# Attention outputs by four column blocks of 32 nodes, with the sums as a 33rd column

## The chip, the cores and the metric

The kernel runs on one Trainium2 chip, on 8 cores. Each core computes 8 of the 64 graphs with the same program and all weights; the cores exchange nothing. The metric is the device time of the slowest core, in microseconds. Before the change the median of 3 runs is 370.5 us (367.67 to 370.53).

## What is computed

A graph has 128 nodes with 384 features. Four blocks follow each other, each behind a layer norm and a ReLU, each added to the residual `x`: three layers of a directed graph convolution, two layers of a bilinear attention, and one block of attention with 12 heads of 32 features. The change is mainly about the last:

```python
q = _split_heads(input_graph @ Wq + bq)
k = _split_heads(input_graph @ Wk + bk)
v = _split_heads(input_graph @ Wv + bv)
scores = jnp.einsum('bhqd,bhkd->bhqk', q, k) / jnp.sqrt(jnp.asarray(HD, input_graph.dtype))
adj_e = adj[:, None, :, :]
scores = scores + beta * adj_e
scores = jnp.where(adj_e > 0, scores, jnp.asarray(-9000000000000000.0, scores.dtype))
probs = jax.nn.softmax(scores, axis=-1)
out = jnp.einsum('bhqk,bhkd->bhqd', probs, v)
return out.transpose(0, 2, 1, 3).reshape(input_graph.shape[0], input_graph.shape[1], D)
```

## The kernel before

Each engine has its own program, written out by hand in order, and waits on semaphores for the others. The 8 graphs of a core are two halves (`n`) of four graphs (`g`), and a layer is a step `t` per half. A product with weights is three matmuls of rounded operands (high x high, high x low, low x high: lines 118 to 120); ScalarE writes the high part of a weight or a state, VectorE the low part. Transposes, scores of the heads and outputs of the attention are plain fp32 matmuls, and each of those with fp32 operands leaves two records of load and matmul in the trace; a transpose leaves one.

The attention walks over 16 units `v`: two per graph, each with half of the heads (6 transposes of exponents of 128 x 128). Per unit the engines do this.

- TensorE (`attention`, L664 and on): at an even unit the head scores of the next graph (`head_scores`, L622), then the 6 transposes of the unit's exponents into banks 5 and 6 (`transpose_prob`, L636). Behind them, at an even unit, `outputs` of the graph before (L653): 12 matmuls, the head's value (128 nodes x 32) stationary and its transposed exponents (128 x 128) moving, four heads side by side in the four column blocks of the array, so that the result is transposed, features by nodes. At an odd unit `transpose_outputs` (L661): three transposes that bring it back. Then comes a piece of the second half's projections (`fill`, lists `FILLS_AFTER`).
- ScalarE: copies bank 5 (`take_probsT`, L839), then the exponents of unit `v` + 2 (`head_exponent`, L849), the values of the heads (`take_value`, L817).
- VectorE: adds the mask to the head scores (`take_head_scores`, L1259), copies bank 6 (L1268), copies the transposed outputs to `outT` (`take_outputs`, L1277; `outT` lies in the `raw_weights` memory). At an odd unit it finishes the graph before (`finish`): it adds up the last 16 partial sums per head (L1282), takes the reciprocal (L1285), and multiplies (L1288). For the last graph it also adds `x` (L1295).
- GpSimd: halves the exponents' rows three times by additions (`sum_heads`, L1435, L1437, L1442) and adds `x` for the other graphs (L1467).

All outputs and their transposes use bank 1: `outputs` of a graph waits until `finish` of the graph before has read it (`ring_free`), and until `outT` is free. SP stores each graph when its sum is there.

At the start TensorE first runs `keep_clock` matmuls on the identity (L438), then `first_projections`. The first product of graph 0 waits per chunk until high and low part of the weights are there (`wait_first_chunk`); `transpose_h(0, 2)` stands behind it. VectorE norms the first four graphs itself (`first_norm`, L920).

## Time and profile before

| | |
|---|---|
| median of 3 runs | 370.5 us (367.67 to 370.53) |
| profiled execution, slowest core | 366.04 us |
| its span, core 3 | 364.3 us (other cores 362.1 to 363.5) |
| TensorE (PE) busy | 354.2 us |
| VectorE (DVE) busy | 301.9 us |
| ScalarE (ACT) busy | 163.5 us |
| GpSimd (POOL) busy | 146.2 us |
| granted TensorE clock, core 3 | 0.994 in the mean |

The profile is one execution, seen from its slowest core. A row of an engine's timeline has its start, its length in us, engine, line, operation, `out<-in` and the number of instructions; in brackets stands how long the engine had been idle before, and what released it. Records of matmuls overlap, as the next begins before the one ahead has left the array: the distance from start to start tells what one costs, not its length. PEld is the load of the stationary side. In the 40 slices each digit is the busy tenths of 9.1 us.

### The profile page before, as it was taken

What the parts mean: (1) busy time and instruction counts of PE and PEld (TensorE: products, weight loads), DVE (VectorE), ACT (ScalarE), POOL (GpSimd) and SP (SyncE); (2) the same over time, 40 slices, a digit from 0 to 9 for tenths busy, and PEclk for the clock granted to TensorE, in tenths of its full rate; (3) what the DMA queues carried; (4) which work ended last, traced back from release to release, by engine and by line L of the source; (5) the groups of instructions that cost most, each with busy time, mean ns of one, the idle gap of its engine ahead of it and who ended that gap; (6) DMA issues with size and microseconds to landing.
All of it is one profiled execution on the core that took longest, in us unless ns stands there. A gap on an engine that the chain in (4) does not pass through costs nothing.

```text
span 364.3 us, 6624 instructions; the slowest of 8 cores (362.1 to 364.3 us)
## 1 busy us (share of the span) xinstructions
PE 354.2 (97%) x2264; PEld 311.4 (85%) x2264; DVE 301.9 (83%) x987; ACT 163.5 (45%) x365; POOL 146.2 (40%) x226
## 2 busy tenths in 40 slices
PE   6999999999999999999999999999999999999993
PEld 5998898898898898899789789789789789878882
DVE  4789899899978868899868699799599996549994
ACT  2533444244333243235356531434522647868990
POOL 3100780683480572690591000000000129636885
PEclk9999999999999999999999999999999999999997
DMA  7999940100200300210010004200000000001011
GB/s 184 313 273 270 135 114 3 65 0 2 66 2 13 118 1 7 72 52 2 2 55 12 0 1 130 67 2 0 2 0 0 3 0 2 1 4 43 24 45 65
DMA packets 9616, 19.55 MB, mean 54 GB/s; under 512 B 1648, under 2 KB 6640, under 8 KB 9456
## 3 DMA queue, kind: packets, MB, share of 16 engines
q1 hardware_dynamic: 9584, 19.14, 18.9%
q8 instruction: 18, 0.29, 0.3%
q14 instruction: 14, 0.11, 0.1%
HBM read 17.57 MB, written 1.57 MB: 53 GB/s over the span
## 4 chain that ended last, share of the span: by engine, by line
PE 93%; DVE 4%; DMA 1%; issue 1%; ACT 1%; SPq 0%; DVEq 0%
PE bank L118 22%; PE bank L120 21%; PE bank L119 21%; PE bank L363 5%; PE bank L433 4%; PE bank L434 4%; PE bank L555 3%; PE bank L636 3%; PE bank L402 2%; PE bank L622 2%; PE bank L653 2%; DMA features<-in_x 1%; DVE mixed L1127 1%; DVE h L1197 1%; PE bank L661 1%; PE bank L424 1%
## 5 line engine op out<-in xcount | busy, mean ns | idle before, releaser
L118 PE MATMUL bank<-weights_high,hT 128*128 128x384 f32 x288 | 101.4, 352 | 0.0
L120 PE MATMUL bank<-weights_high,hT 128*128 128x384 f32 x288 | 97.1, 337 | 0.0
L119 PE MATMUL bank<-weights_low,hT 128*128 128x384 f32 x288 | 96.7, 336 | 0.0
L118 PEld LDWEIGHTS bank<-weights_high,hT 128*128 128x128 f32 x288 | 54.3, 189 | 1.7 <-issue 0.8
L119 PEld LDWEIGHTS bank<-weights_low,hT 128*128 128x128 f32 x288 | 54.4, 189 | 0.9
L120 PEld LDWEIGHTS bank<-weights_high,hT 128*128 128x128 f32 x288 | 54.2, 188 | 0.0
L957 DVE TENSOR_TENSOR proj<-bank,directed_bias 128x384 f32<-128x384 f32 x72 | 38.9, 551 | 9.6 <-PE bank L120 9.3
L118 PE MATMUL bank<-hT,weights_high 128*128 128x512 f32 x108 | 44.2, 409 | 0.0
L120 PE MATMUL bank<-hT,weights_low 128*128 128x512 f32 x108 | 42.2, 390 | 0.0
L119 PE MATMUL bank<-hT,weights_high 128*128 128x512 f32 x108 | 42.1, 390 | 0.0
L732 ACT ACTIVATE h<-h,shift,rstd 128x384 f32<-128x384 f32 x24 | 17.0, 707 | 46.7 <-POOL shift L1377 46.7
L1418 POOL TENSOR_TENSOR std<-var,half_const 128x2 f32<-128x2 f32 x8 | 6.1, 766 | 76.4 <-DVE var L1176 76.4
L712 ACT ACTIVATE hT<-bank 128x384 fp32r<-128x384 f32 x48 | 21.3, 489 | 26.8 <-PE bank L363 26.8
L1358 POOL TENSOR_TENSOR pre_rstd<-pre_var,minus_half 128x2 f32<-128x2 f32 x14 | 10.1, 718 | 57.5 <-DVE pre_var L906 57.5
L1368 POOL TENSOR_TENSOR inv<-var,minus_half 128x1 f32<-128x1 f32 x24 | 13.5, 563 | 45.2 <-DVE var L1015 45.2
L937 DVE SCALAR_TENSOR_TENSOR hT<-bank,hT 128x384 fp32r<-128x384 f32 x48 | 24.7, 550 | 6.4 <-ACT hT L712 6.4
L849 ACT ACTIVATE scores<-scores,minus_max 128x128 f32<-128x128 f32 x96 | 30.0, 395 | 0.0
L769 ACT ACTIVATE mixed<-bank 128x512 fp32r<-128x512 f32 x24 | 14.4, 599 | 33.6 <-PE bank L120 33.6
L1384 POOL TENSOR_TENSOR h<-h,directed_beta 128x384 f32<-128x384 f32 x24 | 27.5, 1147 | 1.9
L1127 DVE TENSOR_TENSOR mixed<-bank,mixed 128x512 fp32r<-128x512 f32 x24 | 16.5, 689 | 12.3 <-ACT mixed L769 12.0
L707 ACT ACTIVATE h<-features,pre_shift,pre_rstd 128x384 f32<-128x384 f32 x28 | 18.3, 702 | 18.8 <-DVE pre_shift L932 18.6
L1259 DVE CUSTOM_DVE_ANT_0 scores<-bank,minus_edge_bias 128x128 f32<-128x128 f32 x96 | 21.4, 285 | 5.3 <-PE bank L622 5.3
(130 smaller groups left out, 754.0 us busy)
## 6 DMA issues: line engine op xcount, KB each, us to landing
raw_weights<-in_weights SPq DMA_DIRECT2D x17, 576.0 KB, 4.8
out<-features SPq DMA_DIRECT2D x8, 192.0 KB, 1.9
directed_bias<-in_directed_bias SPq DMA_DIRECT2D x1, 1152.0 KB, 15.8
features<-in_x SPq DMA_DIRECT2D x4, 192.0 KB, 4.0
features<-in_x SPq DMA_DIRECT2D x1, 768.0 KB, 11.0
raw_weights<-in_weights SPq DMA_DIRECT2D x3, 192.0 KB, 5.8
directed_bias<-in_directed_bias SPq DMA_DIRECT2D x3, 192.0 KB, 7.2
directed_gamma<-in_directed_gamma SPq DMA_DIRECT2D x1, 576.0 KB, 9.3
```

The costliest lines, as they stand in the source:

```text
L118: pe.matmul(out, left[0], right[0], start=start, stop=False)
L119: pe.matmul(out, left[0], right[1], start=False, stop=False)
L120: return pe.matmul(out, left[1], right[0], start=False, stop=stop)
L363: last = pe.transpose(hT_bank_of(t, g)[:, c * P:(c + 1) * P], h[:, t % HALVES, g, c * P:(c + 1) * P], ident[:, :])
L707: act.activation(h[:, t % HALVES, g, :], features[:, graph(t, g), :], ACT.Identity, bias=pre_shift[:, g:g + 1], scale=pre_rstd[:, g:g + 1] ...
L712: act.activation(hT[:, t % HALVES, :, 0, g, :], hT_bank_of(t, g)[:, 0:FEATS].rearrange("p (c n) -> p c n", c=CHUNKS), ACT.Relu).then_inc(h ...
L849: last = act.activation(scores[:, g % 2, k, :], scores[:, g % 2, k, :], ACT.Exp, bias=minus_max[:, g % 2, k // ROW_TILES, j:j + 1], scale= ...
L937: dve.scalar_tensor_tensor(hT[:, t % HALVES, :, 1, g, :], hT_bank_of(t, g)[:, 0:FEATS].rearrange("p (c n) -> p c n", c=CHUNKS), 0.0, hT[:, ...
L957: dve.tensor_tensor(proj[:, g, m, :], w_bank[n % MATS][:, 0:FEATS], d_bias[:, t // HALVES, m, :], ALU.add)\
L1127: dve.tensor_tensor(mixed[:, 1, out_chunk, :, side, :], mix_bank[n % 2][:, :].rearrange("p (g n) -> p g n", g=GROUP), mixed[:, 0, out_chun ...
L1259: last = dve.tensor_tensor_reduce(scores[:, g % 2, c * ROW_TILES + j, :], head_bank[j][:, c * NODES:(c + 1) * NODES], minus_edge_bias[:, g ...
L1384: pool.tensor_tensor(at, at, d_beta[:, t // HALVES, :], ALU.add)\
```

## The change

The outputs are computed with the sides exchanged. For each head, four matmuls take 32 nodes' columns of the transposed exponents as the stationary side (128 x 32), and the head's value with a 33rd column of ones as the moving side (128 x 33). The result of a column block lands on its 32 partitions, nodes by features, so no transpose of the outputs is left, and its 33rd column is the sum of the exponents, so GpSimd's `sum_heads` and VectorE's reduction go. `head_value` is 33 wide per head; VectorE writes the ones at the very start, and TensorE waits for them once.

The last graph's outputs are written in two halves, one per unit, to banks 2 and 4 instead of bank 1 (`last_outputs`, `finish_last`), and each half is finished by itself; the store waits for both.

At the start, `first_product` replaces the first product: matmuls with the high part of the weights wait only for it, those with the low part come last; the transposes of graph 2 and graph 1's score move in behind the first chunk. On VectorE `first_norm(2)` moves ahead of `split_first_low(0)`, and `pre_norm_stats(1, 0)` behind `add_scores(0)`.

```diff
-        head_value = sb("head_value", [P, HALVES, GROUP, HEADS, HEAD])
+        head_value = sb("head_value", [P, HALVES, GROUP, HEADS, WIDE])
...
+        last_bank = [head_bank[0], head_bank[2]]
...
-                        sp.wait_ge(last_y_ready, 1)
+                        sp.wait_ge(last_y_ready, SETS)
...
+            def first_product():
+
+                into, w = w_bank[0][:, 0:FEATS], [part[:, 0, :, :] for part in w_of(0)]
+                for c in range(CHUNKS):
+                    pe.wait_ge(*((first_high_done, c + 1) if c < CHUNKS - 1 else (high_done, 1)))
+                    for part in (0, 1):
+                        pe.matmul(into, hT_of(0, c, 0)[part], w[0][:, c, :], start=(c == 0 and part == 0), stop=False)
+                    if c == 0:
+                        transpose_h(0, 2)
+                        high_score(0, 1)
+                for c in range(CHUNKS):
+                    pe.wait_ge(*((first_low_done[c], 1) if c < CHUNKS - 1 else (split_done, 1)))
+                    last = pe.matmul(into, hT_of(0, c, 0)[0], w[1][:, c, :], start=False, stop=(c == CHUNKS - 1))
+                last.then_inc(proj_in_psum, 1)
...
+            def output(into, n, g, k):
+                for b in range(ROW_TILES):
+                    nodes = slice(b * BLOCK, (b + 1) * BLOCK)
+                    last = pe.matmul(into[nodes, k * WIDE:(k + 1) * WIDE], probsT[:, g % 2, k % ROW_TILES, k // ROW_TILES, nodes],
+                                     head_value[:, n, g, k, :], start=True, stop=True)
+                return last
...
-                for c in range(ROWS):
-                    for j in range(ROW_TILES):
-                        last = pe.matmul(into[j * HEAD:(j + 1) * HEAD, c * NODES:(c + 1) * NODES], head_value[:, n, g, c * ROW_TILES + j, :],
-                                         probsT[:, g % 2, j, c, :], start=True, stop=True)
-                last.then_inc(outT_in_psum, 1)
-
-            def transpose_outputs(graph_nth):
-                n, g = graph_nth // GROUP, graph_nth % GROUP
-                pe.wait_ge(outT_ready, graph_nth + 1)
-                for c in range(ROWS):
-                    last = pe.transpose(ring_of(n, f"O{g}")[:, c * P:(c + 1) * P], outT[:, c * P:(c + 1) * P], ident[:, :])
+                for k in range(HEADS):
+                    last = output(ring_of(n, f"O{g}"), n, g, k)
                 last.then_inc(out_in_psum, 1)
+
+            def last_outputs(s):
+
+                n, g = LAST_GRAPH
+                if s == 0:
+                    pe.wait_ge(head_value_ready, nth(n, g))
+                    pe.wait_ge(heads_ready, GRAPHS * ROW_TILES)
+                for part, copied in enumerate((pT_ready_act, pT_ready_dve)):
+                    pe.wait_ge(copied, (GRAPHS - 1) * SETS + s + 1)
+                    for c in range(ROWS):
+                        last = output(last_bank[s], n, g, c * ROW_TILES + s * TILES + part)
+                last.then_inc(last_in_psum, 1)
...
-                        if v % SETS == 0:
-                            outputs(v // SETS - 1)
-                        else:
-                            transpose_outputs(v // SETS - 1)
+                    if v >= SETS and v % SETS == 0:
+                        outputs(v // SETS - 1)
...
-                outputs(GRAPHS - 1)
-                transpose_outputs(GRAPHS - 1)
+                for s in range(SETS):
+                    last_outputs(s)
...
+            pe.wait_ge(ones_ready, 1)
...
-                pre_norm_stats(1, 0)
                 take_projection(0, 1, matrices=(1,))
                 add_scores(0)
+                pre_norm_stats(1, 0)
...
-                if v // SETS >= 2:
-                    dve.wait_ge(half_sums_done, v // SETS - 1)
...
+            def finish(n, g):
+
+                wide = ring_of(n, f"O{g}")[:, 0:HEADS * WIDE].rearrange("p (k n) -> p k n", k=HEADS)
+                dve.wait_ge(out_in_psum, nth(n, g))
+                dve.reciprocal(inv_sum[:, g % 2, :], wide[:, :, HEAD]).then_inc(inv_sum_done, 1)
+                dve.wait_ge(inv_sum_done, nth(n, g))
+                dve.tensor_tensor(h[:, n, g, :].rearrange("p (k n) -> p k n", k=HEADS), wide[:, :, 0:HEAD],
...
+            def finish_last():
+                n, g = LAST_GRAPH
+                for part in range(SETS):
...
+                    wide = of_tiles(last_bank[part][:, 0:HEADS * WIDE])
...
+                    dve.wait_ge(last_in_psum, part + 1)
+                    dve.reciprocal(sums, wide[:, :, :, HEAD]).then_inc(inv_sum_done, 1)
...
-                    if v >= SETS and v % SETS == 0:
-                        take_outputs(v // SETS - 1)
...
+                finish_last()
+
+            dve.memset(head_value[:, :, :, :, HEAD:WIDE], 1.0).then_inc(ones_ready, 1)
...
+            first_norm(2)
             split_first_low(0)
             take_hT_low(0, 1)
-            first_norm(2)
...
-                sum_heads(0)
-                for graph_nth in range(GRAPHS):
-                    if graph_nth + 1 < GRAPHS:
-                        sum_heads(graph_nth + 1)
```

TensorE's order at the end, from the transposes of unit 13 on (L636, of exponents, L661, of outputs), with the bank each line writes. Before:

```order
L636 MATMUL bank5<-ident,scores 128x128 x3
L636 MATMUL bank6<-ident,scores 128x128 x3
L661 MATMUL bank1<-ident,raw_weights 128x128 x3
L636 MATMUL bank5<-ident,scores 128x128 x3
L636 MATMUL bank6<-ident,scores 128x128 x3
L653 MATMUL bank1<-probsT,head_value 32x128 x12
L636 MATMUL bank5<-ident,scores 128x128 x3
L636 MATMUL bank6<-ident,scores 128x128 x3
L661 MATMUL bank1<-ident,raw_weights 128x128 x3
L653 MATMUL bank1<-probsT,head_value 32x128 x12
L661 MATMUL bank1<-ident,raw_weights 128x128 x3
```

And in the changed kernel, where the outputs are L646:

```order
L638 MATMUL bank5<-ident,scores 128x128 x3
L638 MATMUL bank6<-ident,scores 128x128 x3
L638 MATMUL bank5<-ident,scores 128x128 x3
L638 MATMUL bank6<-ident,scores 128x128 x3
L646 MATMUL bank1<-head_value,probsT 32x33 x48
L638 MATMUL bank5<-ident,scores 128x128 x3
L638 MATMUL bank6<-ident,scores 128x128 x3
L646 MATMUL bank2<-head_value,probsT 32x33 x24
L646 MATMUL bank4<-head_value,probsT 32x33 x24
```

The transposes of the outputs are gone, a block of 12 matmuls has become one of 48, and the last graph's block is two of 24 in banks of their own.

VectorE's last rows, from its copy of unit 14 (L1268) on. Before:

```order
L1268 COPY probsT<-bank 128x384 [waits pT_in_psum]
L1277 COPY raw_weights<-bank 128x384 [waits out_in_psum,outT_in_psum]
L1268 COPY probsT<-bank 128x384 [waits pT_in_psum]
L1282 TENSOR_REDUCE head_sum<-raw_weights 128x12 [waits part_sums_ready]
L1285 RECIPROCAL inv_sum<-head_sum 128x12 [waits head_sum_done]
L1288 TENSOR_TENSOR h<-bank,inv_sum 128x384 [waits out_in_psum,inv_sum_done]
L1277 COPY raw_weights<-bank 128x384 [waits out_in_psum,outT_in_psum]
L1282 TENSOR_REDUCE head_sum<-raw_weights 128x12 [waits part_sums_ready]
L1285 RECIPROCAL inv_sum<-head_sum 128x12 [waits head_sum_done]
L1288 TENSOR_TENSOR h<-bank,inv_sum 128x384 [waits out_in_psum,inv_sum_done]
L1295 TENSOR_TENSOR features<-h,features 128x384 [waits head_out_ready,bias_added]
```

And in the changed kernel:

```order
L1273 COPY probsT<-bank 128x384 [waits pT_in_psum] x2
L1280 RECIPROCAL inv_sum<-bank 128x12 [waits out_in_psum]
L1282 TENSOR_TENSOR h<-bank,inv_sum 128x384 [waits inv_sum_done]
L1297 RECIPROCAL inv_sum<-bank 128x3x2 [waits last_in_psum]
L1299 TENSOR_TENSOR h<-bank,inv_sum 128x3x64 [waits inv_sum_done]
L1303 TENSOR_TENSOR features<-h,features 128x3x64 [waits head_out_ready,bias_added]
L1297 RECIPROCAL inv_sum<-bank 128x3x2 [waits last_in_psum]
L1299 TENSOR_TENSOR h<-bank,inv_sum 128x3x64 [waits inv_sum_done]
L1303 TENSOR_TENSOR features<-h,features 128x3x64 [waits head_out_ready,bias_added]
```

Copy and reduction are gone, and the last graph is two rounds of three instructions over half of the columns each.

TensorE's start, from the first product on (L118 to L120 are its three matmuls per chunk, L402 a score, L363 the transposes of a state). Before:

```order
L118 MATMUL bank<-weights_high,hT 128x384 [waits first_low_done_0,hT_ready]
L119 MATMUL bank<-weights_low,hT 128x384
L120 MATMUL bank<-weights_high,hT 128x384
L402 MATMUL bank<-hT 128x256 [waits hT_ready]
L402 MATMUL bank<-hT 128x256 x2
L118 MATMUL bank<-weights_high,hT 128x384 [waits first_low_done_1]
...
L118 MATMUL bank<-weights_high,hT 128x384 [waits split_done]
...
L363 MATMUL bank<-ident,h 128x128 [waits hT_ready,h_ready_a]
```

And in the changed kernel:

```order
L376 MATMUL bank<-weights_high,hT 128x384 [waits first_high_done]
L376 MATMUL bank<-weights_high,hT 128x384
L361 MATMUL bank<-ident,h 128x128 [waits hT_ready,h_ready_a]
L361 MATMUL bank<-ident,h 128x128 x2
L405 MATMUL bank<-hT 128x256 [waits hT_ready]
...
L376 MATMUL bank<-weights_high,hT 128x384 [waits high_done]
...
L382 MATMUL bank<-weights_low,hT 128x384 [waits first_low_done_0]
L382 MATMUL bank<-weights_low,hT 128x384 [waits first_low_done_1]
L382 MATMUL bank<-weights_low,hT 128x384 [waits split_done]
```

The three matmuls with the low weights have moved to the end, and the transposes of graph 2 from behind the product into it.

## Rows read from the trace of the kernel before

**Rows 1.** The page, parts 1 and 2: busy shares, and PE by slices.
```profile
PE 354.2 (97%) x2264; PEld 311.4 (85%) x2264; DVE 301.9 (83%) x987; ACT 163.5 (45%) x365; POOL 146.2 (40%) x226
...
PE   6999999999999999999999999999999999999993
```

**Rows 2.** The page, part 4: the chain that ended last, by engine.
```profile
PE 93%; DVE 4%; DMA 1%; issue 1%; ACT 1%; SPq 0%; DVEq 0%
```

**Rows 3.** Busy time by stage: length, PE, PEld, DVE, ACT, POOL, clock, DMA, GB/s.
```profile
340.00:350.00 10.00, 10.00 (x136) 8.81 (x137) 9.63 (x57) 9.22 (x29) 8.33 (x9) 1.00 0.12 42
```

**Rows 4.** Timeline of PE in the attention, one graph's outputs and transposes.
```profile
346.88 0.82 PE L636 MATMUL bank<-ident,scores 128*128 128x128 f32 x6
...
347.54 0.49 PE L661 MATMUL bank<-ident,raw_weights 128*128 128x128 f32 x3
...
347.96 0.95 PE L622 MATMUL bank<-qkT 32*128 32x128 f32 x24
...
349.64 0.86 PE L653 MATMUL bank<-probsT,head_value 128*32 128x128 f32 x24
...
350.43 0.44 PE L118 MATMUL bank<-weights_high,hT 128*128 128x384 f32 x1
```

**Rows 5.** The same block of L653 in windows of 0.06 to 0.1 us.
```profile
349.64 0.16 PEld L653 LDWEIGHTS bank<-probsT,head_value 128*32 128x32 f32 x8 [0.17 <-issue]
...
349.64 0.32 PE L653 MATMUL bank<-probsT,head_value 128*32 128x128 f32 x4
...
349.77 0.51 PE L653 MATMUL bank<-probsT,head_value 128*32 128x128 f32 x12
...
349.88 0.51 PE L653 MATMUL bank<-probsT,head_value 128*32 128x128 f32 x12
```

**Rows 6.** Timeline of PEld around rounded matmuls of 128 columns each side.
```profile
22.10 0.41 PEld L417 LDWEIGHTS bank<-ident_rounded,cross 128*128 128x128 f32 x3
22.43 0.19 PEld L118 LDWEIGHTS bank<-weights_high,hT 128*128 128x128 f32 x1
```

**Rows 7.** The page, part 3: the queue that brings TensorE's instructions.
```profile
q8 instruction: 18, 0.29, 0.3%
```

**Rows 8.** Timeline of PE and DVE at the end.
```profile
355.55 0.87 PE L636 MATMUL bank<-ident,scores 128*128 128x128 f32 x6
...
356.46 0.56 DVE L1268 COPY probsT<-bank 128x384 f32<-128x384 f32 x1 [0.23 <-PE bank L636]
356.94 0.34 DVE L1282 TENSOR_REDUCE head_sum<-raw_weights 128x12 f32<-128x192 f32 x1
357.31 0.23 DVE L1285 RECIPROCAL inv_sum<-head_sum 128x12 f32<-128x12 f32 x1
357.58 0.56 DVE L1288 TENSOR_TENSOR h<-bank,inv_sum 128x384 f32<-128x384 f32 x1
...
358.24 0.86 PE L653 MATMUL bank<-probsT,head_value 128*32 128x128 f32 x24 [1.40 <-DVE h L1288]
...
359.16 0.56 DVE L1277 COPY raw_weights<-bank 128x384 f32<-128x384 f32 x1 [1.02 <-PE bank L653]
...
360.78 0.56 DVE L1288 TENSOR_TENSOR h<-bank,inv_sum 128x384 f32<-128x384 f32 x1 [0.54 <-PE bank L661]
361.44 0.56 DVE L1295 TENSOR_TENSOR features<-h,features 128x384 f32<-128x384 f32 x1
```

**Rows 9.** Timeline of PE at the start: two product matmuls, graph 3's transposes.
```profile
14.27 0.33 PE L119 MATMUL bank<-weights_low,hT 128*128 128x384 f32 x1
14.44 0.34 PE L120 MATMUL bank<-weights_high,hT 128*128 128x384 f32 x1
...
14.75 0.55 PE L363 MATMUL bank<-ident,h 128*128 128x128 f32 x3
```

**Rows 10.** Timeline of PE on core 0, the transposes of the deltas.
```profile
26.04 0.95 PE L424 MATMUL bank<-ident,e 128*128 128x128 f32 x4
26.76 0.41 PE L118 MATMUL bank<-weights_high,hT 128*128 128x384 f32 x1
```

103 lines of the change are left out of this document (30 added, 73 removed).

## The prediction

> **What bounds the kernel now.** I read the page from the top. Its first part says how full each engine is and its second where. TensorE is busy for 97% of the span, and in the 40 slices it leaves tenths free only in the first and in the last [rows 1]. The chain that ended last confirms it: 93% of it is matmuls and 4% VectorE [rows 2]. So a change pays only if it makes TensorE's stream shorter, or shortens one of the two ends in which TensorE waits. Work removed from VectorE or GpSimd in the middle pays nothing by itself. The table by stage shows how near the second engine is: in 340 to 350 us TensorE is busy for all of the 10 us and VectorE for 9.63 [rows 3]. The execution under the profile took 366.0 us with a span of 364.3. The sum below is made against these. The runs' median is 370.5, so I carry the difference over to it.
>
> **The steady part, six graphs.** Per graph the kernel now runs 12 output matmuls (24 records [rows 4]), a VectorE copy, and three transposes. Behind the change there are 48 matmuls, so 96 records, each with 32 stationary columns and 33 moving ones, and no transposes. What leaves is simple: six transposes before the three start 0.66 us ahead of them (346.88 to 347.54), so one costs 0.11 us and three cost 0.33; the rest of the 0.42 us to the next line is the turn to another tile shape, which stays, as it then follows the other transposes [rows 4].
>
> What comes has no row with its shape, so I build it from the present block. That one runs from 349.64 to 350.43, 0.79 us. Inside it, four matmuls have started by 349.70, and the groups behind start at 349.77 and 349.88 [rows 5]. So the four column blocks run side by side, a group of four takes 0.109 us, six groups take 0.65, and 0.14 is start and drain. The 0.109 is the moving side, 128 columns. A 33 column matmul needs 33/128 of it, 0.028 us. Next the stationary side. Rounded matmuls with a short moving side show it alone: three loads of 128 columns start at 22.10 and the next at 22.43, 0.11 us each [rows 6]. A load of 32 columns is then about 0.028 us too; and in the present block eight of them start in 0.06 us, a second one in each column block [rows 5]. Load and matmul of neighbours overlap. I take 0.031 us for a group of four, a tenth above both. Then a new block is 0.14 + 24 x 0.031 = 0.88 us, and a graph changes by 0.88 - 0.79 - 0.33 = -0.24 us.
>
> The bounds of this price are far apart. From below: groups of 0.028 give 0.81 us, so -0.31 per graph. From above: if what a record costs is not its columns but itself, the present block divided by its records, 0.79/24 = 0.033 us each, gives 3.2 us for 96, so +2.0 per graph. I stay near the lower one, since four starts in 0.06 us contradict a fixed 0.033 for each start.
> The Trainium skill speaks against this change: TensorEngine Tiling (Array Packing), section Instruction Overhead, says that a matmul of free dimension 1 takes as long as one of 60, and TensorE: Matmul & The Clock Gate, section What's actually happening, gives a floor of about 25 ns from start to start. Taken one after the other that would be an estimated 2.4 us for a block. The trace's groups of four do not agree with a floor across column blocks; inside one column block no run here shows one, and 25 ns there would change nothing.
>
> Five graphs pass so before the last stretch: -1.2 us. The sixth output block stands ahead of the transposes of unit 13 without its own three removed yet, +0.09. VectorE has to keep up: it loses the copy L1277 and the reduction L1282, 0.56 and 0.34 us [rows 8], so 0.9 us per graph where it now has 0.37 free in ten. Bank 1 must be read by `finish` before the next block of outputs; without those two instructions it comes earlier too. ScalarE keeps its work and is the nearest to a new bound: 9.22 of the ten us, which hold about two graphs, so TensorE may give up 0.8 us there and gives up 0.5. Its one edit, writing 32 of 33 columns per head, I cost at nothing under that cover. GpSimd loses 24 additions that nobody but `finish` and the score step waited for. The instruction stream of TensorE grows by 552 loads and 552 matmuls (768 - 192 - 24) on 2,264 of each [rows 1]; it arrives by a queue that carried 18 packets in the whole run [rows 7], and some four more are no load.
>
> **The end.** Here TensorE waits and the path goes through VectorE. The transposes of unit 15 start at 355.55, when ScalarE has freed their bank, and this does not change except by the shift above [rows 8]. VectorE's copy of unit 15 starts at 356.46. From there, now: reduction, reciprocal, product for graph 6, then TensorE's outputs of graph 7 at 358.24 (it idled 1.40 us for that product), the copy, transposes, the product at 360.78, the addition at 361.44, which ends at 362.00 [rows 8]. After: the reciprocal of graph 6 at 356.94 (0.48 behind the copy), its product 0.27 later, at 357.21. Graph 7 has banks 2 and 4, so its two halves wait for no reader of bank 1. TensorE is through its first half 0.51 us (0.14 + 12 x 0.031) after the transposes, at 356.94, and through the second at about 357.6, since that waits for the copy that ends at 357.01. VectorE comes later than that: reciprocal 357.69, product 357.96, addition 358.42 (0.66 as from 360.78 to 361.44, less 0.20 as it has half the columns), second reciprocal 358.70, product 358.97, addition 359.43, its end 359.79. That is 2.2 us before 362.00, and TensorE has a reserve of 1.1 us: with that cover gone, each further 0.1 us of a half block costs 0.1. SP issues the same store behind it.
>
> **The start.** The first product runs its six matmuls with the high weights before the low parts exist, and the third graph's norm moves ahead on VectorE. On this core TensorE is dense there. What it waits for is the fourth graph's state: 0.31 us from the last product at 14.44 to the transposes at 14.75, against 0.17 from one product to the next (14.27 to 14.44), so about 0.13 to gain [rows 9]. Other cores show a second wait that the later `pre_norm_stats` aims at: on core 0 the four transposes of the deltas take 0.72 us to the next matmul, from 26.04 to 26.76, instead of 4 x 0.11 [rows 10]. I count 0.13, for the slowest core has no second one. The `memset` of ones stands on a VectorE that waits for its first states to land; with that cover gone it would be a few tenths.
>
> **Sum:** -1.2 + 0.09 - 2.2 - 0.13 = -3.4 us: 362.6 for the profiled execution, 367.1 against the median.
>
> **The rivals.**
> (a) Each record costs its own time, one after the other. For it: the present block holds 0.033 us per record, and no matmul with fewer than 128 moving columns exists in this trace. Against it: the groups of four. It gives 5 x 2.04 + 2.37 = 12.6 us up to unit 13, about 1 more at the end, where the half blocks of 1.7 us eat the reserve and the gain: slower, about 380 us on the profiled time, 384 on the median. It decides from a block of about 1.45 us on: there the loss of 5 x 0.33 + 0.66 eats the 2.3 us of the two ends.
> The estimate of 2.4 us per block from the Trainium skill's TensorE: Matmul & The Clock Gate would make it about 7 us slower than now.
> (b) Half way: a group takes 0.055 us, twice what I take, because load and matmul of one column block do not overlap. A block is then 0.14 + 24 x 0.055 = 1.46 us, +0.34 per graph; 1.7 + 0.67 - 2.2 - 0.13 + 0.2 for the end is +0.2: no change, 370.7.
> (c) The end does not shorten: the half blocks come late because a copy or the turn between tile shapes is dearer. Then only -1.2 is left, 369.3. The order of the copies speaks against it, with 1.1 us of reserve.
>
> **How the numbers follow.** My forecast (blocks of 0.8 to 1.1 us, end shortened) gets 0.62, (a) 0.17, (b) 0.16, (c) 0.05. The prediction is the first, 367.1 us; by itself it would reach from 364 to 369. A measurement of this kernel can tell about 1%, 3.7 us, from no change, and my forecast is 0.9%, so half of it is faster. Faster: 0.31 + 0.02 of (b) = 0.33. Slower: (a) 0.17, 0.02 of (b), 0.02 of (c) = 0.21. Same: 0.46. The range runs from 363.5 (the lower bound of the block, 5 x 0.07 us more, and the 3 us by which the runs before differ) to 373.0, where (a) is left out.
>
> **What would show it.** In the changed kernel the output line (L646) has 768 records, starting in groups of four about 0.03 us apart, and from its first to the next line 0.88 us. No transposes of the outputs, copy or reduction are left. A graph of the steady part is 0.24 us shorter from its outputs to the next graph's. The last addition ends 3.4 us earlier than 362.00, and TensorE's wait of 1.40 us is gone. Wrong it would be if groups start 0.05 or 0.10 us apart, if TensorE waits ahead of the outputs for `finish`, or if a wait for an instruction fetch shows up inside a block.

## The result, and the profile after

The changed kernel takes 365.98 us in the median of 20 runs (363.96 to 368.43), the kernel before 367.69 us (20 runs on the same chip). The ratio is 0.9953 with a 95% interval of 0.9937 to 0.9969. So it is faster by 0.5%, 1.7 us, where I had predicted 0.9%, 3.4 us: within 1% of before, as forecast, with half of the gain. A second comparison on another chip, five rounds, gave 0.9969 (0.9960 to 0.9977), 1.1 us.

The page of the changed kernel, slowest core: parts 1, 2, 3 and 4, to be read beside [rows 1], [rows 2] and [rows 7].

```profile
PE 355.4 (97%) x2816; PEld 312.8 (85%) x2816; DVE 297.2 (81%) x975; ACT 163.3 (45%) x365; POOL 119.3 (33%) x202
...
PE   5999999999999999999999999999999999999894
...
q8 instruction: 22, 0.36, 0.4%
...
PE 91%; DVE 5%; DMA 1%; issue 1%; ACT 1%; SPq 0%; DVEq 0%
```

TensorE has its 552 further matmuls, and slice 38, in the attention, is no longer full. The instruction queue carried 22 packets instead of 18, the four that I had counted.

This profiled execution took 368.4 us with a span of 366.7 on core 3. That span can't be set against 364.3: its core ran the first layer below the full 2.4 GHz, as the table by stage shows.

```profile
20.00:35.00 15.00, 15.00 (x82) 14.91 (x82) 12.20 (x50) 4.90 (x13) 1.40 (x2) 0.81 0.99 273
```

So I compare by stretches, each between the first starts of the same instructions on TensorE, as the median over the eight cores of one profiled execution each, in us:

| stretch | before | after | predicted |
|---|---|---|---|
| first graph convolution to first head scores (code unchanged) | 269.51 | 269.94 | 0 |
| to the transposes of unit 14: five graphs and a sixth block | 50.54 | 51.13 | -1.1 |
| to the transposes of unit 15 | 2.30 | 2.12 | 0 |
| to the end of the last addition | 6.09 (core 3: 6.45, core 6: 6.39) | 4.52 | -2.2 |
| to the end of the span | 2.28 | 2.28 | 0 |

The second row is the surprise: it ranges over the cores from 50.53 to 50.56 before and from 50.76 to 51.77 after. It is a loss of 0.6 us where 1.1 us of gain was forecast; the last two stretches ahead of the end of the span give 1.75 us, and the first row takes 0.4 us back. Cores 2 and 3 take 271.07 and 270.99 us in the first row; they are the two that ran the first layer at the lower clock. Between slowest cores the landing of the first states adds a scatter of its own: the first convolution starts anywhere from 30.7 to 35.0 us on the eight cores.

In 340 to 350 us, all of it at the full clock, TensorE was busy for 10.00 us before [rows 3]. Now:

```profile
340.00:350.00 10.00, 8.92 (x275) 7.67 (x274) 6.83 (x44) 8.02 (x26) 2.02 (x2) 1.00 0.07 24
```

It is idle for 1.08 us, while VectorE, ScalarE and GpSimd all have more room than before. The timeline of TensorE shows where. It is the place of [rows 4]: a value fill (L119 to L121), transposes (L638), head scores (L624), outputs (L646).

```profile
339.63 0.33 PE L120 MATMUL bank<-weights_low,hT 128*128 128x384 f32 x1
340.66 0.34 PE L121 MATMUL bank<-weights_high,hT 128*128 128x384 f32 x1 [0.70 <-issue]
340.83 0.82 PE L638 MATMUL bank<-ident,scores 128*128 128x128 f32 x6
341.58 0.95 PE L624 MATMUL bank<-qkT 32*128 32x128 f32 x24
342.46 0.87 PE L638 MATMUL bank<-ident,scores 128*128 128x128 f32 x6
343.26 0.96 PE L646 MATMUL bank<-head_value,probsT 128*32 128x33 f32 x88
344.65 0.27 PE L646 MATMUL bank<-head_value,probsT 128*32 128x33 f32 x8 [0.43 <-issue]
```

Transposes to head scores are 0.75 us (340.83 to 341.58) where they were 1.08 with the three output transposes between them [rows 4]: the 0.33 is gained exactly. But TensorE stops twice, once in the middle of a product, once inside the block of outputs, and `issue` says that it waited for nothing that the profile shows: no semaphore, no engine. All waits of TensorE from 300 us on:

```profile
PE bank L646 <- issue: 1.8, 3, 1.1
PE bank L121 <- issue: 0.7, 1, 0.7
PE bank L638 <- ACT probsT L846: 0.3, 1, 0.3
```

Of the 1.8 us, 0.23 stand ahead of the outputs behind unit 14 (358.90 us), in every kernel with the new outputs. The view says `issue`, but VectorE's product for the graph before runs from 358.24 for 0.56 us, and the outputs start 0.10 us behind its end, as they do behind the wait of 1.40 us [rows 8]: this is the wait for `finish` and bank 1. It was 0.61 us before the change:

```profile
354.76 0.86 PE L653 MATMUL bank<-probsT,head_value 128*32 128x128 f32 x24 [0.61 <-issue]
```

The rest of the 1.8 us are stops inside a block. The suspect for an `issue` in the middle of a product is the arrival of instructions. The DMA view of 337.80 to 339.30 us, the stretch before the first stop, has one packet of the instruction queue:

```profile
q8 instruction: 1, 0.02, 6.0%
```

It is 16 KB, lands at 339.28, and TensorE resumes at 340.66, 1.38 us later. The next one lands at 343.09 and the block resumes at 344.65, 1.56 us later.
The Trainium skill, Runtime: NRT & Kernel Launch, section Instruction fetch mechanics, says that instructions arrive in blocks of 16 KiB, 256 of them, and that the fetch is hidden since instructions are issued slower than they arrive. The size agrees with the packet; that it is hidden does not, with 0.70 and 0.43 us idle here.

A block of outputs that nothing interrupts, and the line behind it:

```profile
354.02 1.03 PE L646 MATMUL bank<-head_value,probsT 128*32 128x33 f32 x96
354.99 0.44 PE L119 MATMUL bank<-weights_high,hT 128*128 128x384 f32 x1
```

It takes 0.96 us; I had forecast 0.88, and the old one took 0.79. The records of one column block do lie beside those of the others. A record is 0.196 us long in the median, and the table by stage finds 48 of them in a window of 0.2 us:

```profile
354.60:354.80 0.20, 0.20 (x48) 0.20 (x36) 0.20 (x3) 0.20 (x2) 0.20 (x1) 1.00 0.00 0
```

48 starts in 0.2 + 0.196 us are 8 ns each, 33 ns for a group of four, instead of 31.

Two more gains are missing ahead of this. Before, at the fill of M4 (L118 for one, the next projection), and after:

```profile
323.24 0.82 PE L636 MATMUL bank<-ident,scores 128*128 128x128 f32 x6
323.89 0.49 PE L661 MATMUL bank<-ident,raw_weights 128*128 128x128 f32 x3
324.18 0.50 PE L118 MATMUL bank<-hT,weights_high 128*128 128x512 f32 x1
```

```profile
326.71 0.82 PE L638 MATMUL bank<-ident,scores 128*128 128x128 f32 x6
327.65 0.50 PE L119 MATMUL bank<-hT,weights_high 128*128 128x512 f32 x1
```

Both take 0.94 us to the projection, though three transposes are gone. The fill writes bank 0, and has to wait until ScalarE has copied M3 out of it (L831, 326.91 to 327.60 on core 3). The three transposes used to lie over that wait. The head scores two units later wait likewise for M5's copy: the source view of L624 lists, as the release of TensorE's idle time,

```profile
  ACT qkT L831: 0.4, 1
```

From the transposes at 334.72 to these scores it is 0.94 us, not 0.75. Together the two take back 0.33 + 0.19 = 0.52 us.

The end, VectorE, GpSimd and TensorE, beside [rows 8] (behind its wait of 1.40 us TensorE had a second one there, 0.67 us for VectorE's copy L1277):

```profile
360.81 0.56 DVE L1273 COPY probsT<-bank 128x384 f32<-128x384 f32 x1 [1.55 <-PE bank L638]
361.28 0.22 DVE L1280 RECIPROCAL inv_sum<-bank 128x12 f32<-128x12 f32 x1
361.54 0.56 DVE L1282 TENSOR_TENSOR h<-bank,inv_sum 128x384 f32<-128x384 f32 x1
362.01 0.18 DVE L1297 RECIPROCAL inv_sum<-bank 128x6 f32<-128x6 f32 x1
362.23 0.36 DVE L1299 TENSOR_TENSOR h<-bank,inv_sum 128x192 f32<-128x192 f32 x1
362.70 0.75 DVE L1303 TENSOR_TENSOR features<-h,features 128x192 f32<-128x192 f32 x1
363.38 0.18 DVE L1297 RECIPROCAL inv_sum<-bank 128x6 f32<-128x6 f32 x1
...
364.06 0.36 DVE L1303 TENSOR_TENSOR features<-h,features 128x192 f32<-128x192 f32 x1
```

```profile
362.24 1.00 POOL L1453 TENSOR_TENSOR features<-h,features 128x384 f32<-128x384 f32 x1 [2.28 <-DVE h L1282]
```

```profile
359.89 0.88 PE L638 MATMUL bank<-ident,scores 128*128 128x128 f32 x6
360.70 1.05 PE L646 MATMUL bank<-head_value,probsT 128*32 128x33 f32 x86
362.89 0.31 PE L646 MATMUL bank<-head_value,probsT 128*32 128x33 f32 x10 [1.14 <-issue]
```

VectorE runs the order that I had written down without a gap, and the waits of 1.40 and 0.67 us are gone. Two things stand out. The first half's addition takes 0.75 us, the same instruction a little later 0.36, and GpSimd adds `x` to graph 6 from 362.24 to 363.24. And TensorE's second half stops for 1.14 us before its last ten records, so that it is through at about 363.2 instead of 361.8.

### The profile page after: what moved, and what is told of

It reads as the page before. It is cut to its first block, busy times and chain, and to the rows that moved or that the text cites. A ratio compares the mean times of both kernels' runs of the same rounds, so it can differ in the third digit from the quotient of the medians.

```text
span 366.7 us, 7663 instructions; the slowest of 8 cores (360.4 to 366.7 us)
## 1 busy us (share of the span) xinstructions
PE 355.4 (97%) x2816; PEld 312.8 (85%) x2816; DVE 297.2 (81%) x975; ACT 163.3 (45%) x365; POOL 119.3 (33%) x202
## 3 DMA queue, kind: packets, MB, share of 16 engines
HBM read 17.57 MB, written 1.57 MB: 52 GB/s over the span
## 4 chain that ended last, share of the span: by engine, by line
PE 91%; DVE 5%; DMA 1%; issue 1%; ACT 1%; SPq 0%; DVEq 0%
PE bank L119 22%; PE bank L121 21%; PE bank L120 21%; PE bank L361 4%; PE bank L436 4%; PE bank L437 4%; PE bank L557 3%; PE bank L638 3%; PE bank L405 2%; PE bank L624 2%; PE bank L646 2%; DMA features<-in_x 1%; DVE features L952 1%; PE bank L427 1%; DVE weights_low L1033 1%
## 5 line engine op out<-in xcount | busy, mean ns | idle before, releaser
L119 PE MATMUL bank<-weights_high,hT 128*128 128x384 f32 x285 | 100.7, 353 | 0.0
L121 PE MATMUL bank<-weights_high,hT 128*128 128x384 f32 x285 | 96.5, 339 | 0.7 <-issue 0.7
L120 PE MATMUL bank<-weights_low,hT 128*128 128x384 f32 x285 | 96.2, 337 | 0.0
L119 PEld LDWEIGHTS bank<-weights_high,hT 128*128 128x128 f32 x285 | 54.2, 190 | 1.0
L120 PEld LDWEIGHTS bank<-weights_low,hT 128*128 128x128 f32 x285 | 54.3, 191 | 0.9
L121 PEld LDWEIGHTS bank<-weights_high,hT 128*128 128x128 f32 x285 | 54.1, 190 | 0.0
L119 PE MATMUL bank<-hT,weights_high 128*128 128x512 f32 x108 | 44.2, 409 | 0.1
L121 PE MATMUL bank<-hT,weights_low 128*128 128x512 f32 x108 | 42.1, 390 | 0.0
L120 PE MATMUL bank<-hT,weights_high 128*128 128x512 f32 x108 | 42.1, 389 | 0.0
L1388 POOL TENSOR_TENSOR h<-h,directed_gamma 128x384 f32<-128x384 f32 x24 | 26.2, 1092 | 0.1
```

Source lines behind the costliest of these rows:

```text
L119: pe.matmul(out, left[0], right[0], start=start, stop=False)
L120: pe.matmul(out, left[0], right[1], start=False, stop=False)
L121: return pe.matmul(out, left[1], right[0], start=False, stop=stop)
L1388: pool.tensor_tensor(at, at, d_gamma[:, t // HALVES, :], ALU.mult).then_inc(d_scaled, 1)
```

## The experiments

**My theory** after reading both traces: the outputs edit pays what its records cost, a little over the estimate, and three things take it back: the arrival of instructions (one or two stops per core in the middle, 0.15 to 0.70 us each, and one of 0.74 to 1.30 us at the end), two waits that lost their cover (0.5 us), and at the end GpSimd's addition beside VectorE's (0.4 us). **Rivals**: the start edits cost or give time; the stops belong to the output matmuls themselves (bank, column blocks), not to instructions; the halves give the end nothing. In the numbers below "the middle" is the stretch from the first head scores to the transposes of unit 14, and "the end" that from unit 15's transposes to the end of the last addition. Ratios are against the kernel before on the same chip.

### The start edits alone, and the outputs alone

The kernel before with only `first_product`, `first_norm(2)` moved and `pre_norm_stats(1, 0)` moved:

```diff
-                project(0, 0, matrices=(0,))
-                transpose_h(0, 2)
+                first_product()
```

> The kernel before with only the start edits (first_product, first_norm(2) ahead of split_first_low(0), pre_norm_stats(1, 0) behind add_scores(0)). The changed kernel's core 0 reaches the matmul behind the transposes of the deltas 0.97 us earlier than before (25.79 against 26.76 us). If that is the edits' own work, this kernel is 0.6 to 1.0 us faster than before (ratio 0.9973 to 0.9984) and its last score transposes of the deltas have no wait. If it is only where the states landed and when the clock rose in that one execution, it stays within 0.2 us, as my prediction counted (0.13 us).

Measured: 365.62 us, ratio 0.9999 (0.9986 to 1.0012). The middle is 50.51 to 50.56, the end 6.09 and 6.45. In the time the start edits show nothing, but this interval is 0.5 us wide to either side. The traces tell more. Core 4, VectorE's statistics of the fourth graph's state and TensorE's transposes of it, before and in this run:

```profile
11.24 0.55 DVE L910 BATCH_NORM_STATS2 pre_stats<-features 128x6 f32<-128x384 f32 x1
...
14.13 0.55 PE L363 MATMUL bank<-ident,h 128*128 128x128 f32 x3
```

```profile
10.90 0.56 DVE L914 BATCH_NORM_STATS2 pre_stats<-features 128x6 f32<-128x384 f32 x1
...
13.38 0.49 PE L363 MATMUL bank<-ident,h 128*128 128x128 f32 x3
```

From one to the other it is 2.89 us, and 2.48 here, where the third graph's transposes no longer stand between them. The median over the cores that ran there at the full clock is 2.88 or 2.89 in the three kernels with the old start (before, and two runs below) and 2.36 to 2.46 in all with the new one. So the start edits do gain, some 0.4 us of a core's time, three times the 0.13 us of the prediction. The interval above just holds that. What of it reaches the slowest core hangs on when its states land.

The changed kernel without them:

> The changed kernel with the start of the kernel before. Theory: the attention alone gives about 1.0 us or less: from the first head scores to the transposes of unit 14 it is 0.2 to 1.2 us longer than before (50.5 us), and from the transposes of unit 15 to the last addition 1.5 us shorter (6.1 us). Ratio 0.996 to 0.999. Rival, my prediction's sum: 3.3 us from the attention alone, ratio 0.991.

Measured: 365.39 us, ratio 0.9980 (0.9968 to 0.9993); middle 50.70 to 51.69, end 4.52 to 4.60. Gains and losses from the first head scores on are those of the outputs, then. The ratio is nearer to 1 than the changed kernel's in either of its comparisons, 0.9953 and 0.9969; the second of these was made on another chip, and the start edits' 0.4 us is of the size of the difference.

### Shifting the instructions

```diff
                     for c in range(CHUNKS):
+                        if 2 <= t < 6 and t * 36 + (g * MATS + m) * CHUNKS + c < 72 + 128:
+                            pe.wait_ge(built, 7)
```

Waits that have long been fulfilled, 150 us ahead of the attention. Most were merged into matmuls; 15 remained as instructions of their own, which move what follows by 15 places in the blocks of 256.

> The changed kernel with 128 more waits on TensorE's queue, on a semaphore that was passed long ago, in the third to sixth step. They cost nothing there if the sequencer is ahead of the array. Theory (instruction fetch): packets of 16 KB hold 256 instructions, so all borders move by half a packet: the waits without a releaser inside the attention (0.70 us at L121 and 0.43 us in L646 on core 3, 0.3 us or more in the blocks at 337 and 342 us on core 0) stand at other places or have other lengths, and each still ends 2.4 to 2.8 us after the start of an instruction packet. Rival (a semaphore, or the small matmuls themselves): the waits stay at the same instructions with the same lengths.

Measured: 364.22 us in the profiled execution. The borders moved by 15 instructions, not by half a packet. The middle is 50.39 to 50.41 us on cores 0 and 5, which now stop nowhere, and 50.7 to 51.4 on the others. The waits of core 4, one of those that stop, inside a block of outputs, from 300 to 352 us:

```profile
PE bank L648 <- issue: 0.6, 1, 0.6
```

Nothing but the place in the stream has changed in the attention. Two such cores are hardly chance: no core of the changed kernel, in either of its profiles, is below 50.72.

The traces settle what the stops are. In all kernels of this study that stop in the attention, over a hundred resumptions on the eight cores, TensorE resumes 1.2 to 1.6 us after a packet has landed. And if one counts TensorE's loads, matmuls and semaphore instructions from the start of the program, every one of these stops, in every kernel and on every core, stands within one of number 4538, 4794, 5050 or 5818: whole multiples of 256 apart. In this run they stand at the same numbers, and so at matmuls that come 15 places earlier in the attention. So the stops are the arrival of instructions, and not a property of the output matmuls. What makes them late is, as I read it, the rate: one even unit's scores, transposes and outputs are 24 + 6 + 96 loads and as many matmuls, 252 instructions in some 2.6 us, and a packet of 256 takes 0.9 to 1.9 us to land and 1.2 to 1.6 us more until its first instruction runs. Before, the same stretch held 24 + 6 + 24 of each.

### One column block after the other

```diff
-                for k in range(HEADS):
-                    last = output(ring_of(n, f"O{g}"), n, g, k)
+                for b in range(ROW_TILES):
+                    for k in range(HEADS):
+                        last = output(ring_of(n, f"O{g}"), n, g, k, (b,))
```

> The changed kernel with the two loops of `outputs` exchanged for graphs 0 to 6: the 12 heads of one column block of the array first, then the next block, so that neighbours do not lie side by side. Theory: then load and matmul of one column block follow each other, 0.03 us per record at the least: 96 records take 0.14 + 96 x 0.03 = 3.0 us instead of the 0.96 us measured, about 2 us more for each of 7 graphs, 12 to 15 us in all. If a record had a cost of its own that does not depend on its column block (my prediction's rival (a)), the block would not change.

Measured: 377.31 us, ratio 1.0300 (1.0278 to 1.0322). A block:

```profile
342.76 2.95 PE L646 MATMUL bank<-head_value,probsT 128*32 128x33 f32 x96
345.63 0.44 PE L119 MATMUL bank<-weights_high,hT 128*128 128x384 f32 x1
```

2.87 us, less 0.14 of start and drain, over 96 is 28 ns per record, against 8 ns with the column blocks in turn. So rival (a) of the prediction, one record after the other, holds for these records when they all go to one column block, and the order of the loops is worth 1.9 us per graph. Seen from one column block the two orders are alike: a record comes every 33 ns in turns and every 28 ns here, and the gain is that four blocks do this beside each other. The middle is 61.8 us on all eight cores, without a stop: at this rate, 252 instructions in some 4.5 us, no instruction comes late. That bears out the rate as the reason.

The estimate of 2.4 us that the prediction worked out from the Trainium skill, TensorE: Matmul & The Clock Gate, section Wait — 56ns, not 53.3ns? (start to start never below some 25 ns), is near these 2.87 us, in this order alone; for column blocks in turn the trace has 8 ns. The figure stands in that section, and not in the one that the prediction names.

Whether the 28 and 33 ns are the moving columns, as the prediction had it (33/128 of 0.109 us is 0.028), or a time that a record takes whatever its columns, stays open: no run changes their number, and both give the same here.

### GpSimd's addition taken off VectorE's

GpSimd adds `x` to one column of graph 6 only, so that graph's output lacks the rest.

```diff
-                            pool.tensor_tensor(at, h[:, n, g, :], at, ALU.add).then_inc(y_ready, 1)
+                            if (n, g) == (1, 2):
+                                at = at[:, 0:1]
+                                pool.tensor_tensor(at, h[:, n, g, 0:1], at, ALU.add).then_inc(y_ready, 1)
```

> The changed kernel, but GpSimd adds only one column of x to graph 6 (that graph's output lacks the rest of x). Its addition of 128x384 runs from 362.24 to 363.24 us on core 3, at the same time as VectorE's first half addition, which takes 0.75 us there where the second one takes 0.36. Theory: the two get into each other's way, so without the large addition VectorE's takes 0.36, and from the transposes of unit 15 to the last addition it is 4.52 - 0.39 = 4.1 us. Rival: the second half of TensorE's outputs, which comes 1.3 us late there, sets that time; then it stays at 4.52.

Measured: 365.01 us in one round. The end is 4.13 us on core 5, 4.23 and 4.25 on two more, and 4.50 to 4.83 on the rest. Core 5, VectorE's two halves:

```profile
358.79 0.36 DVE L1303 TENSOR_TENSOR features<-h,features 128x192 f32<-128x192 f32 x1
359.06 0.19 DVE L1297 RECIPROCAL inv_sum<-bank 128x6 f32<-128x6 f32 x1
```

Core 3, TensorE and VectorE:

```profile
357.26 0.31 PE L646 MATMUL bank<-head_value,probsT 128*32 128x33 f32 x10 [1.57 <-issue]
```

```profile
356.65 0.36 DVE L1303 TENSOR_TENSOR features<-h,features 128x192 f32<-128x192 f32 x1
357.61 0.20 DVE L1297 RECIPROCAL inv_sum<-bank 128x6 f32<-128x6 f32 x1 [0.61 <-PE bank L646]
```

On every core the addition is back at 0.36 us, so 0.39 us of it was GpSimd's. But only where the last ten output records come in time does that reach the end; on core 3 VectorE then waits 0.61 us for them. The two losses lie over each other: taking away one uncovers the other, and that is why this run gains little.
The Trainium skill, SBUF — State Buffer, section Who interferes with whom, says that a VectorE instruction with two inputs in SBUF and a GpSimd one that reads SBUF exclude each other, the later one waiting. The trace agrees: with the full addition on GpSimd, VectorE's ends 0.21 us after GpSimd's (363.45 against 363.24), and it is 0.36 us long without it. It does not take its full 0.36 us behind GpSimd's end.

### Part of the fill ahead, M4 ahead, and the plain end

The first chunk of each value fill moves ahead of the unit's transposes, so that 256 instructions take longer:

```diff
+                    split = [item for item in FILLS_AFTER.get(v, ()) if item[1][0] == "V"]
+                    for item in split:
+                        fill(*item, chunks=(0,))
                     for i in range(ROWS * TILES):
                         transpose_prob(v, i)
                     if v >= SETS and v % SETS == 0:
                         outputs(v // SETS - 1)
                     for item in FILLS_AFTER.get(v, ()):
-                        fill(*item)
+                        fill(*item, chunks=(1, 2) if item in split else range(CHUNKS))
```

> The changed kernel with each value fill of nine matmuls split: its first three stand between the head scores and the exponents' transposes, the other six behind the outputs as now. The same work in another order. Theory (instruction fetch): the shortest stretch with 256 instructions, now 2.6 us, becomes 3.1, longer than the 2.4 to 3.0 us from the start of a packet until TensorE goes on. So all blocks of outputs last 0.96 us on all cores, and from the first head scores to the transposes of unit 14 it is 50.3 to 50.5 us everywhere (50.8 to 51.8 now): 0.3 to 1.3 us faster than the changed kernel, ratio to before 0.991 to 0.996. Rival (the waits belong to something else in the outputs): no difference.

Measured: 364.76 us, ratio 0.9961 (0.9941 to 0.9982). The middle is 50.49 to 50.65 on five cores, all blocks 0.96 us, and 51.30 to 51.64 on three, which stop once, in the fill behind the third block of outputs. Of the stops in the middle, those at instruction 4794 and 5050 are gone, the one at 4538 is not, so the repair does less than I had expected. The row of core 4:

```profile
336.39 0.34 PE L121 MATMUL bank<-weights_high,hT 128*128 128x384 f32 x1 [0.82 <-issue]
```

The projection M4 ahead of unit 4's transposes instead of behind unit 3's:

```diff
-FILLS_AHEAD = {2: [(1, "M2")]}
-FILLS_AFTER = {0: [(1, "M0")], 1: [(1, "M1")], 2: [(1, "M3")], 3: [(1, "M4")], 4: [(1, "M5")],
+FILLS_AHEAD = {2: [(1, "M2")], 4: [(1, "M4")]}
+FILLS_AFTER = {0: [(1, "M0")], 1: [(1, "M1")], 2: [(1, "M3")], 4: [(1, "M5")],
```

> The changed kernel with the projection M4 of the second half not behind unit 3 but ahead of unit 4's transposes, behind the head scores. Theory: since the transposes of the outputs are gone, M4 comes before ScalarE has taken M3 out of the same bank, a wait of about 0.2 us that those transposes used to hide, and so units 3 to 4 take 4.08 us where 3.8 was due. Moved behind 0.9 us of head scores it waits no longer, so the three steps from unit 3 to unit 6 (4.08 + 3.92 + 1.82 = 9.82 us) shrink by 0.2 to 0.3. The other such wait (head scores for M5, 0.19 us) stays. Rival: M4 was not waiting for ScalarE, the sum stays 9.82.

Measured: 365.31 us in one round. Unit 3's transposes are now followed by head scores, and units 3 to 6 take 9.49 us instead of 9.82, 0.33 less. Core 0:

```profile
323.30 0.82 PE L638 MATMUL bank<-ident,scores 128*128 128x128 f32 x6
324.04 0.95 PE L624 MATMUL bank<-qkT 32*128 32x128 f32 x24
```

0.74 us from transposes to scores: the lost cover of M4 is back.

The last graph as a plain seventh, in bank 1, without halves:

```diff
-                for s in range(SETS):
-                    last_outputs(s)
+                outputs(GRAPHS - 1)
```

> The changed kernel with the last graph done as the others: one block of 48 matmuls into bank 1, which waits for `finish` of graph 6, then one reciprocal, product and addition. Theory: from the transposes of unit 15 to the last addition it takes 0.88 (transposes) + 1.2 (copy, reciprocal and product of graph 6) + 0.96 + 0.27 (block) + 0.27 + 0.66 + 0.56 us, about 5.2 in place of 4.52, so the halves and their banks are worth 0.6 to 0.8 us and the missing transposes and copy 0.9. Instruction fetch should not show here, as TensorE waits for VectorE anyway. Rival: the halves give nothing because their second part waits 1.3 us for instructions; then this kernel is as fast as the changed one.

Measured: 366.05 us, ratio 0.9999 (0.9976 to 1.0022). TensorE waits again for bank 1:

```profile
356.87 1.02 PE L646 MATMUL bank<-head_value,probsT 128*32 128x33 f32 x96 [1.43 <-DVE h L1281]
```

The end is 4.86 us at best and up to 5.26, against 4.52. So of the 1.57 us gained at the end, 1.23 come from the missing copy, transposes and reduction on the best cores, and 0.34 or more from the halves.

### Unused memory, and both repairs

Two of four runs on one chip concern the first row of the table of stretches, in which no code had changed. `head_value` is 384 bytes longer, which moves all memory allocated behind it. The kernel before with the same shift:

```diff
         head_value = sb("head_value", [P, HALVES, GROUP, HEADS, HEAD])
+        shift_by = sb("shift_by", [P, 96])
```

> The kernel before with 96 unused floats per partition behind the heads' values, so that everything allocated behind them lies 384 bytes further on, as it does in the changed kernel. Theory: the 0.3 us that the stretch from the first convolution to the first head scores gained (269.4 to 269.6 us before, 269.6 to 270.0 after, with the same code) is a matter of where operands lie; then the 36 score records of the bilinear layers go at 117 ns from start to start in every step instead of 112 ns, the stretch takes about 269.9, and the ratio is 1.001. Rival: it has to do with the instruction stream or with the outputs' edits; then nothing changes here: 269.5 and 1.000.

Measured: the stretch is 269.66 to 269.92 us (269.37 to 269.70 before), ratio 0.9996 (0.9970 to 1.0022). Bilinear scores, from core 0 of the kernel before, and from core 0 of this run, same step:

```profile
218.34 0.28 PE L119 MATMUL bank<-mixed,hT 128*128 128x256 f32 x1
...
219.13 0.28 PE L120 MATMUL bank<-mixed,hT 128*128 128x256 f32 x1
```

```profile
219.03 0.28 PE L119 MATMUL bank<-mixed,hT 128*128 128x256 f32 x1
...
219.98 0.28 PE L118 MATMUL bank<-mixed,hT 128*128 128x256 f32 x1
```

Seven distances in 0.79 us are 113 ns each, eight in 0.95 us are 119 ns. Every core has four such steps of 36 matmuls, and from its first to its last start each takes either about 4.08 or about 4.23 us. Of the 32 steps of a run, the quicker pace has 21 before, 23 with the start edits alone, 1 and 2 in the two runs of the changed kernel, and 2 here. 2.5 more slow steps per core (20 of 8 cores) by 0.15 us are the 0.4 us. In the ratio it doesn't show: the interval is wider than the effect, and the same shift makes this kernel's middle 0.14 us shorter (50.40 against 50.54).

Both repairs together, the changed kernel again, and the repairs with 160 unused floats, which bring the shift to 1024 bytes, all on one chip:

> The changed kernel with both repairs: the first chunk of each value fill ahead of the transposes, and projection M4 ahead of unit 4's transposes. If lost cover and late instructions are separate costs, the gains add: from the first head scores to unit 14's transposes 50.2 us on cores without a stall (50.5 with the first repair alone, less 0.33), and the slowest core about 0.5 to 0.8 us better than the changed kernel, ratio 0.993 to 0.995 against the kernel before. Rival: the late instructions only move to another place, as in the two runs that shifted them; then some cores stay at 51.3 or more and the ratio is that of the changed kernel.

> The changed kernel itself, on the same chip as its repaired forms. Both theories expect the stretch from the first head scores to unit 14's transposes at 50.8 to 51.8 us, differing by core, and the ratio between 0.994 and 0.997. If late instructions depend on where packets end and on when a queue gets through, the cores that wait need not be those of the first profile.

> Both repairs, and 160 unused floats behind the heads' values, so that what is allocated behind them lies 1024 bytes from its place before instead of 384. If the distance between operands matters by its remainder to some power of two, the stretch from the first convolution to the first head scores is back at 269.5 us, 0.3 less than in the run without the unused floats, and the ratio 0.001 lower. Rival: no relation, 269.8 and the same ratio.

| | median us | ratio (95%) | middle, by core |
|---|---|---|---|
| changed kernel | 365.18 | 0.9969 (0.9960 to 0.9977) | 50.72 to 51.69 |
| both repairs | 364.45 | 0.9957 (0.9947 to 0.9968) | 50.16 to 50.59, one 50.91 |
| and the 1024 bytes | 364.11 | 0.9927 (0.9900 to 0.9953) | 50.21 to 50.24, one 51.53 |

The repairs add up: 0.33 us below the run with the first alone, on the cores that do not stop. They don't end the stops, as core 2 of the one and core 5 of the other show, and the ratio, forecast at 0.993 to 0.995, came out at 0.9957, its interval overlapping the changed kernel's. With the 1024 bytes the quicker pace has 20 of 32 steps again, and the first stretch is 269.56 in the median, not 269.97. This version beats both kernels; its own gain over the repairs is only as sure as the two intervals, which overlap from 0.9947 to 0.9953. On its core 1 TensorE has one wait left in the middle, 0.3 us ahead of unit 14's transposes.

## Why the prediction was half right

The direction of the forecast held, and so did its mechanism for the outputs and the end; the sum was two to three times what came. By its steps:

- **What leaves, 0.33 us per graph**: right. 1.96 us from an odd unit to the next before, 1.63 after. But in two of five graphs the removed transposes had covered a wait: of M4's fill all 0.33 came back, of the second graph's scores 0.19. I had read TensorE's end to end and named a cover for VectorE, ScalarE and GpSimd, but not what the removed transposes themselves covered.
- **The block, 0.88 us**: 0.96 measured, groups of 33 to 34 ns instead of 31. Six blocks cost 0.5 us more. The argument for column blocks side by side was right, and rivals (a) and (b) are refuted for this loop order; for the other order (a)'s price, 0.033 us per record, is near the 0.028 measured. That 33/128 of a 128 column matmul gave the right size may be luck in part, since a fixed time per record and column block would give the same. With 0.96 the steady part is -0.16 per graph, and without stops the middle would be 5 x -0.16 + 0.17 + 0.52 = -0.11: measured 50.40 on the two cores that don't stop, -0.14. This fit is closer than the sum deserves, for the shift of memory alone is worth -0.14 in the kernel before, and it is not in the sum.
- **The instruction stream, "some four more are no load"**: this is the step that failed. The packets were counted rightly over the whole span, but they are needed in stretches of 2.6 us, and 0.3 to 1.4 us of the middle (50.72 to 51.77 against 50.40) is spent waiting for them, and up to 1.3 us at the end. A mean over the span does not price a queue whose load comes in bursts. The last line of the prediction named this wait as what would make it wrong.
- **ScalarE and VectorE**: VectorE cost nothing in the middle, as said. ScalarE did: the 0.33 and 0.19 us above are waits for its copies. That it had room over ten microseconds did not show when each copy would be ready.
- **`finish` ahead of the outputs**: the prediction named a wait there as a sign of being wrong, and had none in its sum. The one behind unit 14 was there before and is 0.38 us shorter (0.23 for 0.61), as `finish` comes earlier without the reduction in front of it; less the dearer block, that is about the 0.18 gained from unit 14 to 15.
- **The end, -2.2 us**: -1.57 on most cores and -1.93 on the core that the prediction read; a further -0.18 comes from unit 14 to 15. The prediction had unit 15's transposes wait for ScalarE; in the trace they stand directly behind the outputs, from 354.76 to 355.55. On core 3 before, 0.35 us was the transposes of the outputs, which followed TensorE's two waits there at half the clock, 1.2 GHz (0.90 us long, 0.55 on core 0), and which the change removes. The table by stage of core 3 before has it:

```profile
360.00:361.00 1.00, 0.67 (x3) 0.27 (x2) 0.45 (x2) 0.00 (x0) 0.27 (x1) 0.50 0.00 0
```

  The term missed GpSimd's addition beside VectorE's, 0.39 us. With it gone, and instructions in time, the end is 4.13 us where the prediction's sum gives 4.24. The reserve of 1.1 us that it gave TensorE's second half was used up by one stop of 1.14.
- **The start, -0.13**: too small. The traces show some 0.4 us on a typical core, which the time of the start edits alone could not tell from nothing.
- **The middle of the kernel**, which I took as untouched, lost 0.4 us to a pace that memory placement sets.

The rows of the table of stretches add up to -0.7 us, the two comparisons of slowest cores give -1.7 and -1.1. The table begins at the first convolution, so the 0.4 us of the start edits come on top and make it about -1.1, the second comparison. What makes up the rest of the first is open; the first states land at times that differ more from core to core.

## What to carry to other kernels

When a change multiplies small instructions, count how many stand in the time that one block of instructions takes to arrive, stretch by stretch, and try wide matmuls between dense stretches: here that ended the stops in the middle on five of eight cores. Before instructions are removed from a dense engine, ask which wait they lie over, since that wait comes out in their place. Small matmuls that write different column blocks should take turns; for the records here, one column block after the other costs three times as much.

## What the runs showed that I had not expected

- TensorE's instructions come in packets of 16 KB, 256 instructions. When it has run dry it resumes 1.2 to 1.6 us after the next has landed, and it does so at whole multiples of 256 instructions, on all cores of all kernels here that stop. The kernel before never did.
- Records of 32 stationary and 33 moving columns start 8 ns apart across four column blocks, 28 ns apart within one.
- Bilinear scores, 256 moving columns, go at 113 or at 119 ns from start to start, and a whole step takes 4.08 or 4.23 us, with the same code at the same clock. A shift of 384 bytes in where their operands lie moves 21 quick steps of 32 to 2, and 1024 bytes brings 20 back. Why a step takes one pace or the other stays open.
- A VectorE addition of 192 columns took 0.75 us beside a GpSimd addition and 0.36 us without one.
